# Two neighbouring layer norms that share one Newton iteration, in an attention kernel with a new order on all engines

### What does this kernel compute?

```python
h = (x - mu) * jax.lax.rsqrt(var + LN_EPS) * ln_scale + ln_bias
c_q = h @ w_down_q.T
c_kv = h @ w_down_kv.T
...
q = _apply_rope_subspace(q, DR)
k = _apply_rope_subspace(k, DR)
...
attn = jax.nn.softmax(scores, axis=-1)
out = jnp.einsum('bhqk,bhkd->bhqd', attn, v)
out = out.transpose(0, 2, 1, 3).reshape(b, s, H * DH)
out = out @ w_out.T + residual
...
x = _layernorm(x + _L0_attn_ref(x, ...), axis=-1)
x = _layernorm(x + _L0_ffn_ref(x, ...), axis=-1)
```

### What does the change do?

The two norms keep their own statistics, and these now lie side by side in tiles of 8 columns. A third item, `ln 3`, does the set-up and the Newton steps once for all 8 columns; then one item each (`ln 1, 2` and `ln 2, 2`) applies them to `xn` and `xr`, one right after the other at the start of head 6. The first and the last norm of the stage have 4 columns still. The tables of TensorE, ScalarE and VectorE are new throughout. TensorE's last transposition of a head stands ahead of the second value product, and the place between them is gone. The transposition of the next sequence's input moves from heads 3 and 5 to heads 6 and 7, the three `look` items of VectorE (a scan of network weights loaded into `xn`) from heads 8, 11 and 12 to heads 12 and 14, and the loads and stores around them move in the queue of transfers. The two steps that end the scan are taken from the last sequence's heads: one follows the last `look`, the other the whole stage.

```diff
 PE_PLACES = [
-    {4: [('rb', 7)], 6: [('qk', 0, 0, 2)], 8: [('out', 1, 0)]},
-    {2: [('qk', 0, 1, 2)], 8: [('qk', 1, 0, 2)], 9: [('v', 0, 1)]},
-    {3: [('out', 1, 1)], 6: [('rb', 0)], 8: [('out', 1, 2)], 10: [('qk', 1, 1, 2)]},
-    {4: [('qk', 0, 0, 3)], 8: [('out', 1, 3)], 10: [('hT', 0)]},
-    {4: [('rb', 1)], 8: [('qk', 0, 1, 3)]},
-    {2: [('v', 1, 1)], 7: [('qk', 1, 0, 3)], 9: [('hT', 1)]},
-    {3: [('qk', 1, 1, 3)], 4: [('rb', 2)], 8: [('c', 0)]},
-    {2: [('v', 2, 1)], 5: [('v', 3, 1)], 8: [('c', 1)]},
-    {4: [('qk', 0, 0, 0)], 7: [('rb', 3)], 9: [('qk', 0, 1, 0)]},
-    {4: [('qk', 1, 0, 0)], 8: [('v', 0, 0)]},
-    {4: [('rb', 4)], 8: [('qk', 1, 1, 0)]},
-    {3: [('v', 1, 0)], 8: [('qk', 0, 0, 1)]},
-    {1: [('qk', 0, 1, 1)], 3: [('rb', 5)], 8: [('out', 0, 0)]},
-    {4: [('v', 2, 0)], 8: [('out', 0, 1)]},
-    {0: [('qk', 1, 0, 1)], 4: [('rb', 6)], 8: [('out', 0, 2)], 10: [('qk', 1, 1, 1)]},
-    {2: [('v', 3, 0)], 8: [('out', 0, 3)]},
+    {2: [('rb', 7)], 8: [('out', 1, 0)]},
+    {2: [('qk', 0, 0, 2)], 4: [('qk', 0, 1, 2)], 8: [('out', 1, 1)]},
+    {3: [('qk', 1, 0, 2)], 6: [('rb', 0)], 8: [('out', 1, 2)]},
+    {3: [('qk', 1, 1, 2)], 8: [('out', 1, 3)], 9: [('v', 0, 1)]},
+    {3: [('rb', 1)], 5: [('qk', 0, 0, 3)], 8: [('v', 1, 1)]},
+    {1: [('qk', 0, 1, 3)], 2: [('v', 2, 1)], 6: [('v', 3, 1)], 9: [('qk', 1, 0, 3)]},
+    {3: [('qk', 1, 1, 3)], 4: [('rb', 2)], 8: [('hT', 0)]},
+    {4: [('hT', 1)], 8: [('c', 0)]},
+    {3: [('c', 1)], 8: [('qk', 0, 0, 0)], 10: [('rb', 3)]},
+    {2: [('qk', 0, 1, 0)], 8: [('qk', 1, 0, 0)], 9: [('qk', 1, 1, 0)]},
+    {4: [('rb', 4)], 8: [('out', 0, 0)], 10: [('v', 0, 0)]},
+    {4: [('qk', 0, 0, 1)], 8: [('qk', 0, 1, 1)]},
+    {2: [('v', 1, 0)], 8: [('out', 0, 1)]},
+    {0: [('rb', 5)], 1: [('v', 2, 0)], 4: [('v', 3, 0)], 8: [('out', 0, 2)]},
+    {3: [('qk', 1, 0, 1)], 6: [('qk', 1, 1, 1)], 8: [('rb', 6)]},
+    {8: [('out', 0, 3)]},
 ]
...
 DVE_PLACES = [
-    {3: [('rb', 7)], 6: [('out', 1, 0)]},
-    {0: [('ln', 1, 0), ('rinv', 0)], 3: [('ln', 1, 1)], 6: [('v', 0, 1)]},
-    {2: [('ln', 1, 2), ('out', 1, 1)], 4: [('rb', 0)], 5: [('ln', 1, 3)], 6: [('out', 1, 2)]},
-    {0: [('ln', 1, 4), ('rinv', 1)], 3: [('ln', 1, 5)], 6: [('out', 1, 3)]},
-    {0: [('hT', 0)], 4: [('rb', 1)]},
-    {0: [('ln', 2, 0), ('ln', 2, 1)], 3: [('v', 1, 1)]},
-    {0: [('rinv', 2), ('ln', 2, 2), ('hT', 1)], 3: [('rb', 2)], 6: [('ln', 2, 3)]},
-    {0: [('c', 0)], 2: [('v', 2, 1)], 4: [('v', 3, 1), ('ln', 2, 4)], 6: [('rinv', 3), ('c', 1)]},
-    {5: [('rb', 3)], 6: [('look', 0)]},
-    {2: [('rinv', 4)], 6: [('ln', 2, 5)]},
-    {0: [('v', 0, 0)], 4: [('rb', 4)]},
-    {0: [('look', 1)], 4: [('v', 1, 0)]},
-    {0: [('rinv', 5)], 3: [('rb', 5)], 6: [('look', 2)]},
-    {0: [('out', 0, 0)], 3: [('v', 2, 0)], 6: [('out', 0, 1), ('rinv', 6)]},
-    {3: [('rb', 6)], 6: [('out', 0, 2)]},
-    {3: [('v', 3, 0)], 6: [('rinv', 7), ('out', 0, 3)]},
+    {3: [('rb', 7)], 6: [('ln', 1, 0)]},
+    {0: [('out', 1, 0), ('rinv', 0)], 2: [('ln', 1, 1)]},
+    {0: [('out', 1, 1)], 3: [('rb', 0)]},
+    {0: [('out', 1, 2)], 4: [('rinv', 1)], 5: [('out', 1, 3)], 6: [('ln', 2, 0)]},
+    {0: [('v', 0, 1)], 2: [('ln', 2, 1), ('rb', 1)], 3: [('ln', 3, 0)], 6: [('v', 1, 1)]},
+    {0: [('ln', 3, 1), ('ln', 3, 2), ('rinv', 2)], 2: [('v', 2, 1)], 5: [('v', 3, 1)]},
+    {0: [('ln', 1, 2), ('ln', 2, 2)], 3: [('rb', 2)], 6: [('hT', 0)]},
+    {3: [('hT', 1)], 6: [('c', 0)]},
+    {0: [('rinv', 3)], 4: [('c', 1)]},
+    {0: [('rb', 3)], 6: [('rinv', 4)]},
+    {3: [('rb', 4)], 6: [('out', 0, 0)]},
+    {0: [('v', 0, 0)], 6: [('rinv', 5)]},
+    {0: [('look', 0)], 3: [('v', 1, 0)], 6: [('out', 0, 1)]},
+    {0: [('rb', 5)], 1: [('v', 2, 0)], 3: [('v', 3, 0)], 6: [('out', 0, 2)]},
+    {0: [('look', 1)], 4: [('rinv', 6), ('look', 2)]},
+    {0: [('rb', 6)], 3: [('rinv', 7)], 6: [('out', 0, 3)]},
 ]
-LN_PIECE = 4
+NORM_OPS = 2 * TT
+ROOT_OPS = 3 + 3 * NEWTON
 
 OF_PREV = [("rb", 7)] + [("out", 1, t) for t in range(TT)]
 OF_NEXT = PROLOGUE + PROLOGUE_LATE
-LN_OF = {1: 1, 2: -1}
-
-IN_LAST = {("v", 0, 0): ("x", 0), ("v", 1, 0): ("x", 1), ("v", 2, 0): ("low",), ("v", 3, 0): ("flag",)}
+LN_OF = {1: 1, 2: -1, 3: 0}
+
+IN_LAST = {("v", 0, 0): ("x", 0), ("v", 1, 0): ("x", 1)}
...
-        ln_t = [sb(keep, f"ln_{n}", s) for n, s in (("st", [P, TT, 6]), ("mv", [P, TT, 2]), ("ve", [P, TT]),
-                                                    ("vh", [P, TT]), ("y", [P, TT]), ("t", [P, TT]))]
+        ln_t = [sb(keep, f"ln_{n}", s) for n, s in (("st", [P, 2 * TT, 6]), ("mv", [P, 2 * TT, 2]),
+                                                    ("ve", [P, 2 * TT]), ("vh", [P, 2 * TT]), ("y", [P, 2 * TT]),
+                                                    ("t", [P, 2 * TT]))]
...
                 moves(b, 0, 2)
                 moves(b, 1, 2)
                 moves(b, 0, 3)
-                load_look(b, 0, last)
+                if not first:
+                    store_x1(b - 1)
+                if not first:
+
+                    sp.wait_ge(x1_stored, 16 * b)
+                    load_xr(b)
                 moves(b, 1, 3)
                 if last:
                     load_network()
-                if not first:
-                    store_x1(b - 1)
+                load_look(b, 0, last)
+                if not last:
+                    moves(b + 1, 0, 0)
                 load_look(b, 1, last)
                 if not last:
-                    moves(b + 1, 0, 0)
+                    moves(b + 1, 1, 0)
                 load_look(b, 2, last)
-                if not first:
-
-                    sp.wait_ge(x1_stored, 16 * b)
-                    load_xr(b)
-                if not last:
-                    moves(b + 1, 1, 0)
                 if not last:
...
-                    pe.wait_ge(ln1_chain, LN_STEPS * (b + 1))
+                    if isinstance(b, int) and b == 0:
+                        pe.wait_ge(ln_first, LN_STEPS)
+                    else:
+                        pe.wait_ge(xn_normed, TT * b)
...
                     values(b, h, 0)
                     place(h, 6)
+                    transposes(b, h, 3)
                     values(b, h, 1)
-                    place(h, 7)
-                    transposes(b, h, 3)
...
-            def ln1(b):
-                dve.wait_ge(xn_loaded, 16 * b + 16)
-                return layernorm(nc, dve, xn, xn, *ln_t, ln1_chain, LN_STEPS * b)
-
-            def ln2(b):
-                dve.wait_ge(done["out"], 2 * TT * b + 2 * TT)
-                return layernorm(nc, dve, xr, xr, *ln_t, ln2_chain, LN_STEPS * b)
+            ln_half = [t[:, 0:TT] for t in ln_t]
+
+            def ln_x0():
+                dve.wait_ge(xn_loaded, 16)
+                return layernorm(nc, dve, xn, xn, *ln_half, ln_first, 0)
+
+            def ln_xr():
+                dve.wait_ge(done["out"], 2 * TT * NB)
+                return layernorm(nc, dve, xr, xr, *ln_half, ln_last, 0)
 
...
-                norms = [None]
+                ops = [0]
+                start = 0 if first else (2 * NORM_OPS + ROOT_OPS) * b - NORM_OPS
+                stats, mv, ve, vh, y, t = ln_t
+                cols = slice(0, TT) if first else slice(TT, 2 * TT) if last else slice(0, 2 * TT)
+
+                def step(op, *args):
+                    op(*args).then_inc(norm_chain, 1)
+                    ops[0] += 1
+
+                def after():
+                    dve.wait_ge(norm_chain, start + ops[0])
+
+                v = nc.vector
 
                 def norm_piece(b, which, i):
 
+                    at = TT * (which - 1)
+                    rows = xn if which == 1 else xr
                     if i == 0:
-                        norms[0] = (ln1 if which == 1 else ln2)(b)
-                    for _ in range(LN_PIECE):
-                        next(norms[0])
+                        if which == 1:
+                            dve.wait_ge(xn_loaded, 16 * b + 16)
+                        else:
+                            dve.wait_ge(done["out"], 2 * TT * b + 2 * TT)
+                        for k in range(TT):
+                            step(v.bn_stats, stats[:, at + k, :], rows[:, k, :])
+                    elif i == 1:
+                        after()
+                        v.memset(t[:], 0.0)
+                        for k in range(TT):
+                            step(v.bn_aggr, mv[:, at + k, :], stats[:, at + k, :])
+                    else:
+                        after()
+                        for k in range(TT):
+                            ins = v.tensor_scalar(rows[:, k, :], rows[:, k, :], mv[:, at + k, 0:1],
+                                                  y[:, at + k:at + k + 1], ALU.subtract, ALU.mult)
+                            ins.then_inc(xn_normed if which == 1 else xr_normed, 1)
+
+                def root_piece(i):
+
+                    c = cols
+                    if i == 0:
+                        after()
```

(84 more changed lines are left out.)

### Where does the old version spend its time?

How to read it: one execution, slowest core, us unless ns; L and a number is a source line. 1 busy time by engine, 2 the same in 40 slices (tenths; PEclk the granted TensorE clock), 3 DMA queues, 4 the chain that set the end, 5 groups by cost and what they waited for, 6 DMA issues and landing times.

```text
span 1874.3 us, 28843 instructions
## 1 busy us (share of the span) xinstructions
PE 1732.6 (92%) x8513; PEld 1385.8 (74%) x8513; DVE 1209.8 (65%) x2087; ACT 1232.2 (66%) x2497; POOL 699.3 (37%) x498
## 2 busy tenths in 40 slices
PE   3489989999999999999999997999999999999997
PEld 1367867777777777776776875888888888888886
DVE  4378789789789789789789778633342424334242
ACT  1379878878888888888878887634443544445342
POOL 0266656666666666666666662000000000000000
PEclk9889999999999999999999999999999999999999
DMA  3454544554554554544544545500000000000000
GB/s 123 105 113 99 134 111 107 136 125 107 143 116 109 144 112 112 146 107 115 148 102 114 143 98 144 242 17 0 23 1 23 22 0 22 0 22 3 20 12 13
DMA packets 72323, 160.93 MB, mean 86 GB/s; under 512 B 18576, under 2 KB 32144, under 8 KB 70544
## 3 DMA queue, kind: packets, MB, share of 16 engines
q1 hardware_dynamic: 72208, 159.74, 33.0%
HBM read 50.61 MB, written 19.92 MB: 38 GB/s over the span
## 4 chain that ended last, share of the span: by engine, by line
PE 55%; POOL 12%; issue 12%; DVE 11%; SPq 4%; ACT 3%; DMA 2%; DVEq 0%; POOLq 0%; ACTq 0%
PE bank L1108 31%; PE ps_s L589 5%; PE ps_t L602 4%; PE bank_y L1108 3%; DVE pt_lo L808 3%; POOL hl L392 3%; PE ps_v L615 3%; POOL rm L376 3%; SPq L411 3%; PE ps_v L616 2%; PE ps_m L550 2%; PE ps_m L563 2%; DVE negmax L802 2%; POOL ua L971 2%; POOL rm L375 2%
## 5 line engine op out<-in xcount | busy, mean ns | idle before, releaser
L808 DVE TENSOR_TENSOR pt_lo<-ps_t,pt_hi 128x512 fp32r<-128x512 f32 x512 | 337.0, 684 | 56.3 <-ACT pt_hi L697 54.6
L688 ACT ACTIVATE ex<-ps_s,negmax 128x512 f32<-128x512 f32 x512 | 348.8, 695 | 35.5 <-DVE negmax L802 34.8
L802 DVE TENSOR_REDUCE negmax<-ps_s 128x2 f32<-128x1024 f32 x256 | 311.2, 1216 | 78.4 <-PE ps_s L589 67.6
L697 ACT ACTIVATE pt_hi<-ps_t 128x512 fp32r<-128x512 f32 x512 | 293.4, 600 | 61.1 <-PE ps_t L602 47.4
L602 PE MATMUL ps_t<-ident,ex 128*128 128x128 f32 x2048 | 294.6, 274 | 21.3 <-DVE pt_lo L808 20.9
L602 PEld LDWEIGHTS ps_t<-ident,ex 128*128 128x128 f32 x2048 | 246.9, 141 | 80.6 <-DVE pt_lo L808 33.4
L589 PE MATMUL ps_s<-k_st,q_st 128*128 128x512 f32 x1024 | 295.1, 411 | 4.1 <-DMA k_st<-hl 4.1
L615 PE MATMUL ps_v<-pt_hi,v_st 128*128 128x512 f32 x512 | 238.8, 466 | 39.3 <-DVE pt_lo L808 37.4
L1214 ACT ACTIVATE whole<-bank,sc 128x512 f32<-128x512 f32 x128 | 88.1, 688 | 249.7 <-PE bank L1108 249.6
L1108 PE MATMUL bank<-act_b,w_r 128*128 128x512 f32 x1024 | 233.4, 389 | 0.0
L1108 PE MATMUL bank<-act_a,w_r 128*128 128x512 f32 x1024 | 233.4, 389 | 0.0
(11 more groups left out here) (106 smaller groups left out, 2482.6 us busy)
## 6 DMA issues: line engine op xcount, KB each, us to landing
k_st<-hl SPq DMA_DIRECT2D x512, 128.0 KB, 2.4
q_st<-hl SPq DMA_DIRECT2D x512, 64.0 KB, 2.0
w_dram<-wf SPq DMA_DIRECT2D x8, 1408.0 KB, 6.4
xn<-wf SPq DMA_DIRECT2D x16, 512.0 KB, 3.9
w_r<-w_dram SPq DMA_DIRECT2D x2, 4096.0 KB, 16.0
xn<-x SPq DMA_DIRECT2D x8, 512.0 KB, 6.9
xr<-x SPq DMA_DIRECT2D x8, 512.0 KB, 4.5
x_dram<-xr SPq DMA_DIRECT2D x8, 512.0 KB, 3.0
```

The source lines that it names most:

```text
L688: nc.scalar.activation(ex[:, h % 2, t, :], ps_s[:, t, :], ACT.Exp, bias=negmax[:, h % 2, t:t + 1], accum_out=rsum[:, h, t:t + 1]).then_inc ...
L697: nc.scalar.activation(pt_hi[:, kt % 2, :], ps_t[:, kt % 2, :], ACT.Copy).then_inc(pt_hi_done, 1)
L802: nc.vector.tensor_reduce(negmax[:, h % 2, 2 * pair:2 * pair + 2], ps_s[:, 2 * pair:2 * pair + 2, :], AX.X, ALU.max, negate=True).then_inc ...
L808: nc.vector.tensor_tensor(pt_lo[:, kt % 2, :], ps_t[:, kt % 2, :], pt_hi[:, kt % 2, :].bitcast(F32), ALU.subtract).then_inc(pt_lo_done, 1)
```

### How long did it take before?

| | before |
|---|---|
| time, median of 3 (lowest to highest) | 1870.92 us (1869.51 to 1874.4) |
| the profiled execution's own time | 1876.09 us |
| its span | 1874.3 us |
| TensorE matmul busy | 1732.6 us (92%) |
| TensorE weight load busy | 1385.8 us (74%) |
| ScalarE busy | 1232.2 us (66%) |
| VectorE busy | 1209.8 us (65%) |
| GpSimd busy | 699.3 us (37%) |
| mean granted TensorE clock | 0.989 |

### Faster or slower?

The edit cost 2.2% of the run time.

The changed kernel took 1914.78 us (median of 4 runs, 1904.6 to 1919.84), the kernel before 1872.1 us beside it (4 runs, 1869.51 to 1874.4): a ratio of 1.0222, with an interval of 1.0177 to 1.0266. It is slower by about 43 us, outside the range that was forecast.

The account below looks back on a forecast made before the run. TensorE was taken to set the pace in the attention, busy 131.66 of 139.84 us, so at most 8.2 us a sequence could be won; about 1.2 over six bodies, some 7 us, other terms roughly cancelling, gave 1864 us, range 1844 to 1884.

Parts of the forecast that it names:

- the norms' work is not itself on TensorE's path: Attention: the removed VectorE work is off the chain, counting only where TensorE waited for pt_lo, 2.8 us a sequence.
- joining saves 4.0 us of VectorE time a sequence: Attention, VectorE: one of two Newton iterations (3.5 us) and three set-up instructions of about 0.16 us fall away, together 4.0 us.
- a transfer could come late: Attention: a look whose load comes too late, with the lump, stops TensorE 2 us more each sequence.
- the way to a slower kernel: Attention: lump with slowed xr blocks (7.8 us) and late look load, about 1885 us; chance of slower 0.27.
- a stop of TensorE costs its length: Attention: the slower case counted TensorE's stop as 2 us more each sequence over seven sequences, with no clock term.
- the lump of eight normalisations in head 6 is the risk, 5.5 us: Start of head 6: eight row blocks normalised together, 5.5 us, against VectorE slack of about 1.2 us a head.
- the gaps which the new order closes and the lumps which it brings cancel: Attention, new order: its lumps were expected to cancel roughly with the gaps it closes.
- What sharing is worth: Attention: about 1.2 of the 4.0 us saved come back each sequence, some 7 us over six bodies.

### Why was the prediction wrong?

The main cause of the measured loss is two new stalls of TensorE in every steady sequence, of 3.4 to 3.9 us each, and the lower clock that each left behind. With the chain of the joint norm moved to the start of head 5 and the load of the next input issued ahead of the copy of weights, the kernel took 1856.4 us against 1914.8, and against 1875.8 for the kernel before timed beside it. Of the 5.1 us that a sequence had gained in length, 3.7 were TensorE's products at the lower clock and 1.4 more idle time; the stalls themselves are 7.3 us, and the new order closed other gaps in return.

- **That the norms' work is not itself on TensorE's path and can be counted by the mean durations of the old order.** This step failed. The chain put into head 4 ran beside GpSimd's rotary products. Its instructions took 1.80, 1.12 and 1.19 us in place of about 0.16, each ending within 0.03 us of a GpSimd instruction, and TensorE stood for 3.9 us. Moving the six instructions of this piece to the start of head 5 gave 20.3 us. The Trainium skill, "SBUF — State Buffer", section "Who interferes with whom", says that VectorE and GpSimd share one port pair as an exclusive lock, that `tensor_scalar` can enter a mode that needs it, and that a VectorE instruction with two SBUF inputs contends for it with a GpSimd instruction that reads SBUF. The timeline agrees, with the ends 0.03 us apart.
- **That joining saves 4.0 us of VectorE time a sequence.** Mis-sized: the joint chain took 5.6 us by its means (1.79 + 0.17 + 0.16, and three times 0.48 + 0.51 + 0.17) where two chains took 8.0, so 2.4 us. The joint set-up instruction alone took 1.79 us where it had taken 0.16.
- **That a transfer could come late.** The forecast named this only as the way to a slower kernel, for another transfer (the scan of weights), and at 2 us a sequence together with the lump of normalisations. It was the load of the input. In the kernel before it was issued at 509.84 us and used at 516.90, 7.1 us later, for a transfer with a median of 6.9 us: there was no slack. The new order asks for it 3.6 us after the issue, in small part because the statistics stand ahead of one more output item, and for the rest because the issue itself comes later in a sequence, behind moves that wait for GpSimd. Issuing the load ahead of the 1408 KB copy alone gave 36.7 us. No run shows why GpSimd's product came later.
- **That a stop of TensorE costs its length.** The forecast had no term for the clock. Behind a gap of 3.9 us that ended at 424.96 us the granted clock was 0.58 and 0.57 in the stretches of 2 us from 426 to 430. The kernel before had gaps up to 1.84 us and none of this in its steady sequences.
- **That the lump of eight normalisations in head 6 is the risk, 5.5 us.** It was none: each took about 0.41 us there, as GpSimd was idle, also the four that had taken 0.98 us before, 3.2 us for the eight by their means, and TensorE's next gap behind it was 0.5 us.
- **That the gaps which the new order closes and the lumps which it brings cancel.** This put the cost of the new places at nothing, and here it failed: they brought the two stalls. Freed of them, with the chain still shared, a sequence takes 136.0 us against 139.7, with 4.4 us of idle time instead of 8.1. With the chain and the load moved in the same way but the norms unshared, the better of two placements takes 140.0 us, about the old 139.7, so the order by itself is not shown to be better. How much is the tables' and how much the swapped transposition and value product was not tried.
- **What sharing is worth.** The forecast said 1.2 us a sequence, some 7 us in all. With the chain and the load moved and the norms unshared, 24 instructions instead of 12, the kernel took 1900.2 us with them in one place and 1875.0 us with nine of them in head 2, against 1856.4 us shared. In this layout sharing is worth 44 or 19 us, since it keeps the chain inside a stretch of about 2 us in which GpSimd waits: the last of its twelve instructions begins at 542.09 us, GpSimd's next at 542.12. Nine unshared instructions that stood in another such stretch, in head 2, made no gap, while the three left in head 5 pushed the chain's last step onto GpSimd's work and cost 4.0 us a sequence.

### What carries over to other kernels?

In this kernel a small VectorE instruction on SBUF operands cost what GpSimd did at its place, not its own length: read both timelines side by side before moving a chain, and look for the stretch in which GpSimd waits. When an order is laid out anew, list each transfer with the time from its issue to its first use, and compare that with its landing time and with what stands ahead of it in the queue. Count a gap of TensorE as long as the ones here (3.4 us and more) at its length plus what the lower clock takes after it.

### What did the runs show of the hardware?

- With gaps of 3.4 to 4.6 us the granted clock stood at 1.2 GHz for 3.4 to 6.8 us (worked out from its means in stretches of 2 us), the longer times beginning within the gap; a product that takes 0.40 us took 0.63. After gaps of 1.0 to 1.8 us it stayed at 2.4 GHz. One such gap a sequence added 1.5 us of busy time in head 4 (133.1 against 131.6) and 2.9 us in head 1 (134.5 against 131.6, with the load late alone).
- With both norms unshared in one place, the last instruction of a Newton step took 0.16 us at 561.16 us, in the gap between two GpSimd instructions (the first ends at 561.11, the second begins at 561.19), while those ahead of it and behind it took 1.1 to 1.3: which instruction is held is a matter of a few hundredths of a microsecond.
- `pt_lo`, with one of its inputs in PSUM, took its usual 0.68 us at 417.90 us beside a GpSimd instruction that ran from 417.87 to 420.27; the small `TENSOR_SCALAR` behind it stood until that one's end.
- A load of 512 KB landed within 4.5 us when it was issued ahead of the 1408 KB copy, and about 7.3 us after its issue when it stood behind it, in the same queue.
